# Two feed-forward stages: the chunk loop written out, and low parts of x ahead of the residual addition

## The diff under test

The loop on the chip in `chunks` becomes a loop in Python, so that all 16 chunks of a stage are written out on every engine, with constants in place of registers. In DVE's step, at m = 4, the low parts of the next chunk's x go ahead of the addition of the second half of y. Attention is as it was.

```diff
@@ chunks
-        with eng.Fori(1, NCH // 2 - 1) as k:
-            c2 = eng.snap(k * 2)
+        for c2 in range(2, NCH - 2, 2):
             step(c2, 0, False, False)
             step(c2 + 1, 1, False, False)
@@ step, in the block of DVE
                 up(m)
                 if m == 0 and not last:
                     ln_gather()
+                if m == 4 and not last:
+                    split_x(c + 1, 1 - p)
                 if m in (3, 4) and not first:
                     residual(c - 1, m - 3)
-                if m == 4 and not last:
-                    split_x(c + 1, 1 - p)
```

## The computation

```python
def ffn(x, w_gate, w_up, w_down):          # integer weights, each times 1/127
    gate = einsum('bsd,hd->bsh', x, wg)
    up = einsum('bsd,hd->bsh', x, wu)
    return einsum('bsh,dh->bsd', silu(gate) * up, wd)

x = x + 0.5 * ffn(layernorm(x), w_gate, w_up, w_down)
x = x + attention(layernorm(x), wq, wk, wv, wo, head_dirs, scale)
x = x + 0.5 * ffn(layernorm(x), w_gate, w_up, w_down)
```

## Where the time went without the edit

| | us |
|---|---|
| median of 3 runs | 1741.4 |
| lowest, highest | 1739.5, 1742.8 |
| the profiled execution | 1742.5 |
| its span, first to last instruction | 1740.7 |
| PE busy in the span | 1600.7 |
| DVE busy | 1204.2 |
| ACT busy | 1020.5 |
| POOL busy | 425.6 |

### Its profile

How to read it: one execution, slowest core, us unless ns; L and a number is a source line. 1 busy time by engine, 2 the same in 40 slices (tenths; PEclk the granted TensorE clock), 3 DMA queues, 4 the chain that set the end, 5 groups by cost and what they waited for, 6 DMA issues and landing times. The chain is left out here.

```text
span 1740.7 us, 35695 instructions
## 1 busy us (share of the span) xinstructions
PE 1600.7 (92%) x12418; PEld 942.5 (54%) x12418; DVE 1204.2 (69%) x2701; ACT 1020.5 (59%) x2032; POOL 425.6 (24%) x656
## 2 busy tenths in 40 slices
PE   5999999638999999999999999999998879999998
PEld 4888888513344344344344344344343337888887
DVE  5565564268888888788888888788787726555563
ACT  5444444117767767767767767667767755344442
POOL 3454454301011111011111111111010004444453
PEclk9999999759999999999999999899999999999999
DMA  7000000220200200200200200200200010010011
GB/s 245 5 0 0 0 0 1 94 59 11 61 23 11 61 24 11 61 23 12 61 23 11 61 23 11 61 23 12 61 23 12 5 56 13 25 36 24 24 36 37
DMA packets 46960, 58.42 MB, mean 34 GB/s; under 512 B 6112, under 2 KB 33504, under 8 KB 46816
## 3 DMA queue, kind: packets, MB, share of 16 engines
q1 hardware_dynamic: 46816, 56.51, 10.5%
HBM read 30.53 MB, written 25.17 MB: 32 GB/s over the span
## 5 line engine op out<-in xcount | busy, mean ns | idle before, releaser
L1037 ACT ACTIVATE at_probs<-at_banks 128x512 f32<-128x512 f32 (+1 forms) x1280 | 634.6, 561 | 291.8 <-PE at_banks L1225 222.3
L1141 DVE TENSOR_REDUCE at_maxima<-at_banks 128x1 f32<-128x512 f32 (+3 forms) x1024 | 532.0, 585 | 118.2 <-PE at_banks L1225 88.2
L1217 PE MATMUL at_banks<-at_k_rows,at_q_rows 27*128 27x512 bf16 (+3 forms) x1536 | 321.8, 338 | 25.6 <-DMA at_q_rows<-q_rows_dram 16.0
L1217 PE MATMUL at_banks<-at_q_rows,at_k_rows 30*128 30x512 bf16 (+3 forms) x1536 | 311.7, 332 | 29.3 <-DVE at_maxima L1141 7.7
L1244 PE MATMUL at_o_ps<-at_probs,at_v_aug 128*32 128x512 f32 (+3 forms) x3072 | 319.3, 503 | 11.0 <-ACT at_probs L1037 5.1
L390 PE MATMUL ffn_gate_up<-ffn_x_hi,ffn_w_hi 128*128 128x512 f32 x768 | 307.0, 400 | 19.0 <-DVE ffn_x_lo L274 11.8
L181 POOL TENSOR_TENSOR ffn_h_lo<-ffn_h_sb,ffn_h_hi 128x512 fp32r<-128x512 f32 x192 | 246.8, 1293 | 261.3 <-ACT ffn_h_hi L210 223.3
L390 PE MATMUL ffn_gate_up<-ffn_x_lo,ffn_w_hi 128*128 128x512 f32 x768 | 303.4, 395 | 0.0
L291 DVE TENSOR_TENSOR ffn_h_sb<-ffn_act_sb,ffn_gate_up 128x512 f32<-128x512 f32 x192 | 131.6, 686 | 235.4 <-PE ffn_gate_up L390 137.5
L217 ACT ACTIVATE ffn_act_sb<-ffn_gate_up 128x512 f32<-128x512 f32 x192 | 114.7, 598 | 306.4 <-PE ffn_gate_up L390 301.1
L1217 PEld LDWEIGHTS at_banks<-at_q_rows,at_k_rows 30*128 30x128 bf16 x1536 | 84.2, 91 | 329.0 <-issue 92.8
(11 more groups left out here) (84 smaller groups left out, 1486.3 us busy)
## 6 DMA issues: line engine op xcount, KB each, us to landing
x<-x_in SPq DMA_DIRECT2D x16, 512.0 KB, 4.4
at_k_rows<-k_rows_dram SPq DMA_DIRECT2D x32, 256.0 KB, 2.7
at_q_rows<-q_rows_dram SPq DMA_DIRECT2D x64, 128.0 KB, 2.1
out<-x SPq DMA_DIRECT2D x16, 512.0 KB, 2.9
q_rows_dram<-at_qk_parts SPq DMA_DIRECT2D x72, 96.0 KB, 2.4
k_rows_dram<-at_qk_parts SPq DMA_DIRECT2D x72, 96.0 KB, 2.4
at_q_rows<-at_max_t SPq DMA_DIRECT2D x256, 3.0 KB
ffn_w_f<-w_gate SPq DMA_DIRECT2D x2, 768.0 KB, 5.1
```

Source lines behind the costliest of these rows:

```text
L1037: nc.scalar.activation(probs[:, (g * NE + u) % PROBS, j, 0:n], banks[:, used[0], 0:n], ACT.Exp).then_inc(exp_done, 1)
L1141: last = nc.vector.tensor_reduce(out, banks[:, used[0], o:o + n], AX_X, ALU.max)
L1217: last = nc.tensor.matmul(banks[:, n, o:o + width], stationary, moving, start=(k == 0), stop=(k == len(pieces) - 1 and not masks))
```

## On the chip

Change in run time: -0.7%.

| | kernel before | changed kernel |
|---|---|---|
| median of 13 runs each, us | 1741.6 | 1732.1 |
| lowest, highest | 1739.3, 1751.3 | 1718.3, 1738.2 |
| ratio of the times, 95% interval | | 0.993 (0.9905 to 0.9955) |
| profiled execution, its span | 1742.5, 1740.7 | 1724.9, 1723.1 |

The changed kernel is faster, by 0.45 to 0.95%. The median lies 6.8 us above the 1725.3 that was said, at the very end of its range (1732.05, where 1721 to 1732 was said), while the profiled execution, 1724.9, is almost on it. The runs of the changed kernel differ by 20 us among themselves. Two things have to be explained: what the change does in every run, and what differs from run to run.

The account below looks back on a forecast made before the run. TensorE, 98% busy in the feed-forward stages, was taken as the bound, standing only at chunk boundaries. 8.1 and 7.9, together 16.1 us, off the profiled 1742.5 gave 1726.4, for the median 1725.3; range 1721 to 1732.

Parts of the forecast that it names:

- The stall and its size: PE's wait for x's low parts at 28 feed-forward chunk boundaries, 0.5 to 0.6 us each, goes wholly: 16.1 us.
- Which edit does it: In the feed-forward stages the new order removes the stall; writing out the loop is worth nothing beside it.
- Rival A: At chunk boundaries the low parts still end last, only constants help: about 4.6 us gained, 1736.8; chance 0.04.
- The low parts beside POOL: On DVE at chunk boundaries, the low parts take 1.29 us with POOL busy, against 1.28: costed at nothing.
- rival B: Before the down product, POOL's h_lo replaces the stall if its pair takes over 0.36 us longer; chance 0.05.
- rival C: Written-out code isn't fetched ahead on PE: 18 packets, 74 us, 1799; slower above 0.9 us per packet; chance 0.04.
- rival D: The feed-forward loops' branches back cost a fetch each today: 41 us more gained, 1684; chance 0.01.
- 71 bytes per instruction: Estimated size of each PE matmul or weight load with its waits, giving about 18 more packets for the written-out loops.
- The median and the range: Whole kernel: median 1725.3 us, range 1721 to 1732, held over 8 in 10.
- some 2 us: Allowance in the range for attention, whose code is the same but starts at another place in its fetched packets.

Follow-up runs that it names:

- the two stages alone: Two kernels, each with both edits in only one feed-forward stage (first or second) of the kernel before: 1737.9 us each, ratios 0.9952 and 0.9942.
- the order alone: Kernel before with only the low parts moved ahead of the residual, loop on the chip kept: 1724.9 us on one chip, 1726.6 on another.
- the extra subtraction: Changed kernel with one 128x512 subtraction more on POOL per chunk, between its low parts of h of m = 4 and 5: 1758.9 us, ratio 1.0078.

## Afterwards

### Why the prediction was right, and where it was off

- **The stall and its size.** Right in every trace of the new order: 0.22 to 0.23 us over all 28 boundaries, the wait gone. The sum said 16.1; the spans from chunk 1 to chunk 15 give 16.9, the two stages alone 16.7 at equal clock, the changed kernel 15.6 on one chip, the order alone 17.4 on both.
- **Which edit does it.** Right: the order alone takes the whole stall. Writing out the loop is worth 3.7 by itself, as part of the same stall, and no gain beside the other edit (a cost of some 2 us isn't excluded). Rival A, for which the low parts would still end last, is out: in the changed kernel they are 1.02 to 1.07 us early at all 28 boundaries.
- **The low parts beside POOL.** Right: 1.29 us, as in the earlier trace rows.
- **POOL's margin (rival B).** Right in size: 0.33 us at the place shown and 0.32 to 0.37 elsewhere, but for two chunks of the first stage with 0.05 and 0.06 (last section), and the extra subtraction turned it into the stall that had been worked out.
- **Code met for the first time (rival C).** The count was 18 packets, the page has 106 - 90 = 16. PE shows no gap from them in the feed-forward stages. Even if the 2 us beside the order alone are theirs, that is about 0.1 us per packet, far under the 0.9 us at which the sign would have turned.
- **Branches back (rival D).** Out: with the loop kept and the order changed, chunk steps are the same 17.46 and 17.60 us as without it. That says less of the rule behind D than the prediction took it to say: the rule, as it is given there, is for a target outside the window, and whether the loop's target lay outside was not worked out (by the prediction's own 71 bytes per instruction the loop's body is 2 x 208 x 71 = 29.5 KB).
- **The median and the range.** This is where it was off. For attention I allowed "some 2 us" and took the spread of runs from three that lay within 3.3 us, 1.9 below and 1.4 above their median. Attention took 1112.4 to 1131.1 us in the four traces above. With more runs the kernel before spans 12, 10 and 18 us on its own, and the changed kernel 20. With the 13 medians, 9.5 us of the 16 show (12.2 with the means of the same runs). The rest was not given back by a new wait in the feed-forward stages: the traces show none. That the clock in attention took it is what the line says: at equal clock the changed kernel is 15.6 us ahead on the second chip. Among the 13 first runs of the kernel before only the profiled one has its clock on record (0.970); at 115 its span is 1744.6, 16.5 above the changed kernel's 13 runs (1728.1). So the forecast's term for the stall held, and that the median came out at the end of the range and not well beyond it is luck as much as margin. That the change itself doesn't shift the clock is likely for these two kernels (111 and 115 us at the lower level on one chip), but the average does differ among the kernels of the experiments, so a small effect isn't excluded.

### What to carry to other kernels

On an engine's hand-written queue, put what another engine waits for at its next step ahead of what is only needed half a step later; the price is read from two timelines, the gain is the measured bubble, and the next bound is the margin of whatever ended second. Count bubbles between starts and not by listed idle time: here 0.60 against 0.34. Before giving a range of under 1%, look whether any stage of the kernel runs at a granted clock under 1.00, and if so, take its spread from many runs, and compare kernels at equal clock.

### What the runs showed of the hardware

- **The clock falls at the same places of attention, in some executions.** A stretch of 10 us ran 56, 80, 109 and 109 matmuls in four executions with the same waits ahead of it. Early in attention the places are the same even where it begins later: in the changed kernel (second time) the clock fell at 308.6, 332.5, 380.3, 482.7 and 725.0, and with attention begun 10.3 us later at 318.8, 342.7, 390.5, 492.9 and 735.2, each 10.2 us later. The fourth of them, in the one and in the other:

```profile
482.70:486.10 3.40, 3.40 (x21) 1.48 (x18) 2.86 (x7) 2.01 (x4) 0.27 (x1) 0.50 0.07 25
...
492.90:496.30 3.40, 3.40 (x22) 1.88 (x20) 3.09 (x8) 2.34 (x5) 0.36 (x1) 0.50 0.10 31
```

Per us at the lower level the kernel loses 0.37 us, less than the 0.5 of a stretch in which PE alone sets the pace. That DVE and ACT set it in part is my reading and wasn't tested. The runs of all kernels had mean clocks from 0.956 to 0.977.

- **Two small delays come with the written-out loop on DVE and POOL.** Six traces have the first stage written out. In five of them up(5) of chunk 9 starts late on DVE, and in five h_lo of chunk 11 on POOL. DVE's timeline of the changed kernel, up(5) of chunk 8 and of chunk 9, then POOL's and PE's behind chunk 9:

```profile
175.86 0.69 DVE L290 TENSOR_TENSOR ffn_h_sb<-ffn_act_sb,ffn_gate_up 128x512 f32<-128x512 f32 x1 [0.69 <-ACT ffn_act_sb L216]
...
193.68 0.69 DVE L290 TENSOR_TENSOR ffn_h_sb<-ffn_act_sb,ffn_gate_up 128x512 f32<-128x512 f32 x1 [1.05 <-ACT ffn_act_sb L216]
...
195.16 1.30 POOL L180 TENSOR_TENSOR ffn_h_lo<-ffn_h_sb,ffn_h_hi 128x512 fp32r<-128x512 f32 x1 [0.27 <-issue]
...
196.51 0.19 PEld L371 LDWEIGHTS ffn_y_ps<-ffn_w_hi,ffn_h_hi 128*128 128x128 f32 x1
```

The wait grows from 0.69 to 1.05, with ACT no later, and POOL's pair then ends at 196.46, 0.05 us ahead of the first down weights instead of 0.35. In the run with the extra subtraction, where PE waits for POOL, it is 0.06 (1527.96 and 1528.02), so here the margin is used up to the last. With the loop kept neither delay is there. The two exceptions are telling: with 28 instructions more in front of DVE's code, DVE's delay was gone from chunk 9 and POOL's was still in chunk 11 (DVE now started up(4) of chunk 2 in the second stage 0.35 late); with one instruction more per chunk on POOL, POOL's was gone from chunk 11 and DVE's was still in chunk 9. That speaks for the places at which fetched packets of each engine's code meet (q14: 64 packets against 54, 8 KB each; whose they are the profile doesn't say); shown it is not. The Trainium skill (Runtime: NRT & Kernel Launch, Instruction fetch mechanics) calls the crossing of a 16 KiB boundary "mostly hidden". PE's timeline agrees, with 16 packets more and no gap; on DVE and POOL some 0.3 us came through, if this is the cause, all of it covered here by POOL's margin.
